# Second group's Q by seven half-size products, another order on VectorE, other pieces of the last FFN tile

### What is the reference?

```python
# src (8, 2048, 1024) float32; D = 1024, H = 8 heads of 128, attention inside blocks of 64 rows
q = (src @ Wq + bq).reshape(B, nb, bs, H, dk)      # k and v in the same way
scores = einsum('bnqhd,bnkhd->bhnqk', q, k) * dk ** -0.5
out = einsum('bhnqk,bnkhd->bnqhd', softmax(scores), v).reshape(B, S, D) @ Wo + bo
x = layernorm(src + out)
y = layernorm(x + einsum('bsi,oi->bso', x, sign(weight)))
```

### Which lines change?

Group 1's Q is made by two sets of the seven products as well; their order is that of `FIRST_Q`, which puts the products that need no sum first. Its sums of Wq (`t1` to `t4`) are made on VectorE between the evictions of group 0's K; the first two sums of x of group 1 move from GpSimd to VectorE, the third and fourth sums of Wk from VectorE to GpSimd, behind both Q sets and ahead of `softmax_out(0)` to `softmax_out(3)`. In all sets the two halves of the rows are now the first and the last two tiles of a group instead of even and odd blocks of 64. In VectorE's program, the `make_u2` and `c11` of set (q, 2, 0) stand ahead of `softmax_max(6)`, and `make_u3` ahead of `softmax_max(7)`. The last FFN tile is made in pieces of 384, 384 and 256 columns instead of 512, 384 and 128, and ScalarE's `normalize(LAST - 3)` stands ahead of `center(LAST)`.

```diff
-LAST_PIECES = [(0, 512), (512, 384), (896, 128)]
+LAST_PIECES = [(0, 384), (384, 384), (768, 256)]
...
-SETS = [(w, g, pair) for w, g in (("k", 1), ("q", 2), ("k", 2), ("q", 3), ("k", 3)) for pair in range(2)]
+SETS = [(w, g, pair) for w, g in (("q", 1), ("k", 1), ("q", 2), ("k", 2), ("q", 3), ("k", 3)) for pair in range(2)]
...
+FIRST_Q = [("p1", 1), ("p2", 0), ("p2", 1), ("p4", 0), ("p4", 1)]
+FIRST_Q += [(step, i) for i in range(2) for step in ("p6", "p7", "p5", "p3")]
...
     u = [("T", i) for i in range(8)] + [("QK", n) for n in range(15)]
-    u += [("X", 0), ("X", 1), ("QK", 15), ("Q1", 0)] + tiles_s(0)
-    u += [("Q1", 1), ("X", 2), ("X", 3)] + [("Q1", n) for n in range(2, 8)]
+    u += [("X", 0), ("X", 1), ("QK", 15), ("p1", 0)] + tiles_s(0) + [("X", 2), ("X", 3)]
+    u += [(step, i) for step, i in FIRST_Q]
...
         def x_block(g, k, b):
-            return xfm[g][:, k * 512:(k + 1) * 512].rearrange("p (a b n) -> p a b n", a=2, b=2)[:, :, b, :]
+            return xfm[g][:, k * 512 + b * 256:k * 512 + (b + 1) * 256]
...
+        def summed_x(g, i):
+            if g == 1:
+                return (dve_s, i) if i <= 2 else (gp_s, i - 2)
+            return gp_s, 4 * (g - 2) + 2 + i
+
+        def summed_weight(w, i):
+            return (gp_wk, i - 2) if w == "k" and i > 2 else (dve_w[w], i)
...
             k0(15)
-            q1(0)
+            step("p1", 0)
             group(scores, 0)
-            q1(1)
             transpose_cast(2)
             transpose_cast(3)
-            for u in range(2, 8):
-                q1(u)
+            for name, i in FIRST_Q:
+                step(name, i)
...
@@ scalar_program @@
             cast_evict(0)
+            keep_p1(0)
             keep_group(0)
-            q1_evict(0)
+            cast_evict(2)
+            keep_p1(1)
             exp(0)
-            cast_evict(2)
-            q1_evict(2)
             exp(1)
-            q1_evict(4)
-            q1_evict(6)
+            keep_p5(0)
+            keep_p5(1)
             v_evict(0)
             exp(2)
             v_evict(1)
...
             z_stats(LAST - 3)
+            normalize(LAST - 3)
             center(LAST)
-            normalize(LAST - 3)
...
@@ vector_program @@
-            for n in range(1, 14, 2):
+            for n in range(1, 8, 2):
+                qk_evict(n)
+            t1("q")
+            t2("q")
+            t3_wq()
+            t4_wq()
+            for n in range(9, 14, 2):
                 qk_evict(n)
             cast_evict(1)
             qk_evict(15)
+            softmax_max(0)
+            cast_evict(3)
+            s1_and_s2()
+            c11(0)
+            softmax_max(1)
+            c11(1)
+            make_u2(0)
+            make_u3(0)
+            c21(0)
+            softmax_max(2)
+            c12(0)
+            make_u2(1)
+            make_u3(1)
+            c21(1)
+            softmax_max(3)
+            c12(1)
+            t1("k")
+            t2("k")
             for t in range(GT):
-                softmax_max(t)
-            q1_evict(1)
-            cast_evict(3)
-            t1("k")
-            q1_evict(3)
-            t2("k")
-            softmax_sum(0)
-            q1_evict(5)
-            softmax_sum(1)
-            t3("k")
-            q1_evict(7)
-            t4("k")
-            softmax_sum(2)
-            softmax_sum(3)
-            t1("q")
+                softmax_sum(t)
             a_set("k", 1, 0)
             ao_evict(0)
-            t2("q")
             a_set("k", 1, 1)
             ao_evict(1)
-            t3("q")
             softmax_max(4)
             softmax_max(5)
             ao_evict(2)
+            i = SET["q", 2, 0]
+            make_u2(i)
+            c11(i)
             softmax_max(6)
+            make_u3(i)
             softmax_max(7)
-            t4("q")
-            a_set("q", 2, 0)
+            c21(i)
+            c12(i)
             softmax_sum(4)
...
@@ gpsimd_program @@
-            s1(1)
-            s2(1)
             s3(1)
             s4(1)
-            softmax_out(0)
-            softmax_out(1)
-            softmax_out(2)
-            softmax_out(3)
+            a_set("q", 1, 0)
+            a_set("q", 1, 1)
+            t3_wk()
+            t4_wk()
+            for t in range(GT):
+                softmax_out(t)
             a_set("k", 1, 0)
```

More of the change, by code:

```diff
@@ L200, in build_program @@
         d_yl = sem("d_yl")
-        pe_t, pe_x, pe_qk, pe_q1 = sem("pe_t"), sem("pe_x"), sem("pe_qk"), sem("pe_q1")
+        pe_t, pe_x, pe_qk = sem("pe_t"), sem("pe_x"), sem("pe_qk")
         pe_v, pe_s, pe_a, pe_o, pe_f = sem("pe_v"), sem("pe_s"), sem("pe_a"), sem("pe_o"), sem("pe_f")
         pe_step = {step: sem(f"pe_{step}") for step in STEPS}
-        act_t, act_x, act_qk, act_q1 = sem("act_t"), sem("act_x"), sem("act_qk"), sem("act_q1")
+        act_t, act_x, act_qk = sem("act_t"), sem("act_x"), sem("act_qk")
         act_p1, act_p5, act_sc, act_v = sem("act_p1"), sem("act_p5"), sem("act_sc"), sem("act_v")
@@ L210, in build_program @@
         act_nmr, act_y, act_half = sem("act_nmr"), sem("act_y"), sem("act_half")
-        dve_t, dve_x, dve_qk, dve_q1 = sem("dve_t"), sem("dve_x"), sem("dve_qk"), sem("dve_q1")
+        dve_t, dve_x, dve_qk = sem("dve_t"), sem("dve_x"), sem("dve_qk")
         dve_brt, dve_bcol, dve_set = sem("dve_brt"), sem("dve_bcol"), sem("dve_set")
+        dve_s, gp_wk = sem("dve_s"), sem("gp_wk")
         dve_w = {w: sem(f"dve_w{w}") for w in "qk"}
@@ L231, in evicted @@
                 return qk_evicted(i)
-            if stage in ("T", "X", "Q1"):
-                even, odd = {"T": (act_t, dve_t), "X": (act_x, dve_x), "Q1": (act_q1, dve_q1)}[stage]
+            if stage in ("T", "X"):
+                even, odd = {"T": (act_t, dve_t), "X": (act_x, dve_x)}[stage]
                 return (odd if i % 2 else even), i // 2 + 1
@@ L241, in x_block @@
         def x_block(g, k, b):
-            return xfm[g][:, k * 512:(k + 1) * 512].rearrange("p (a b n) -> p a b n", a=2, b=2)[:, :, b, :]
+            return xfm[g][:, k * 512 + b * 256:k * 512 + (b + 1) * 256]
         def x_half(g, kh, b):
-            return xfm[g][:, kh * 2048:(kh + 1) * 2048].rearrange("p (a b n) -> p a b n", a=8, b=2)[:, :, b, :]
+            return xfm[g][:, kh * 2048:(kh + 1) * 2048].rearrange(
+                "p (k n) -> p k n", k=4)[:, :, b * 256:(b + 1) * 256]
         def x_sum(g, i):
@@ L255, in w_block, with as_half @@
                 "p (k o) -> p k o", k=4)[:, :, fh * 512:(fh + 1) * 512]
+        def as_half(ap):
+            return ap.rearrange("p (k n) -> p k n", k=4)
+        def summed_x(g, i):
[4 more added lines that the diff above has]
+            return (gp_wk, i - 2) if w == "k" and i > 2 else (dve_w[w], i)
         def w_sum(w, i):
@@ L317, in k0 @@
                 mm.then_inc(pe_qk, 1)
[L319 to L332, removed]
             def product(name, i, x_of, w_of):
@@ L343, in product, with step @@
                 mm.then_inc(pe_step[name], 1)
-            def a_set(w, g, pair):
-                i = SET[w, g, pair]
+            def step(name, i):
+                w, g, pair = SETS[i]
                 def x_plain(kh, b):
@@ L351, in x_summed @@
                 def x_summed(j):
+                    e.wait_ge(*summed_x(g, j))
                     return lambda k: x_sum(g, j)[:, k * 256:(k + 1) * 256]
@@ L357, in w_summed, with a_set @@
                 def w_summed(j):
+                    e.wait_ge(*summed_weight(w, j))
                     return lambda k: w_sum(w, j)[:, k, :]
[L360 to L375, removed]
+                if name == "p1":
+                    if g >= 2:
+                        for j in range(GT):
+                            e.wait_ge(d_xT[(g - 2) * GT + j], 16)
+                    else:
+                        e.wait_ge(act_x, 1)
+                        e.wait_ge(dve_x, 1)
+                    product(name, i, x_plain(0, 0), w_plain(0, 0))
+                elif name == "p6":
+                    product(name, i, x_summed(2), w_summed(2))
+                elif name == "p2":
+                    product(name, i, x_plain(1, 0), w_plain(1, 0))
+                elif name == "p7":
+                    product(name, i, x_summed(3), w_summed(3))
+                elif name == "p5":
+                    e.wait_ge(dve_w[w], 1)
+                    product(name, i, x_summed(1), w_plain(0, 1))
+                elif name == "p4":
+                    if g == 1:
+                        e.wait_ge(act_x, 2)
+                        e.wait_ge(dve_x, 2)
+                    product(name, i, x_plain(1, 1), w_summed(4))
+                else:
+                    product(name, i, x_summed(4), w_plain(1, 1))
+            def a_set(w, g, pair):
+                for name in STEPS:
+                    step(name, SET[w, g, pair])
             def v(t):
@@ L393, in scores @@
                         e.wait_ge(*qk_evicted(n))
-                if j == 0 and g == 1:
-                    e.wait_ge(act_q1, 4)
```

(48 more changed lines are left out.)

### What did one profiled run look like?

How to read it: one execution, slowest core, us unless ns; L and a number is a source line. 1 busy time by engine, 2 the same in 40 slices (tenths; PEclk the granted TensorE clock), 3 DMA queues, 4 the chain that set the end, 5 groups by cost and what they waited for, 6 DMA issues and landing times.

```text
span 313.9 us, 6836 instructions; the slowest of 8 cores (310.1 to 313.9 us)
## 1 busy us (share of the span) xinstructions
PE 293.5 (94%) x2159; PEld 172.2 (55%) x2186; DVE 168.7 (54%) x372; ACT 179.2 (57%) x388; POOL 147.9 (47%) x139
## 2 busy tenths in 40 slices
PE   4899999999995999999999999999999999999991
PEld 1644368856773567766787544444444444444440
DVE  0423047946767455557645674665454545445554
ACT  0403049264253454255864877458777778598794
POOL 0950013966982155595556456623735444453000
PEclk9999999999996899999999999999999999999999
DMA  7999999981019501009959997998397877648335
GB/s 158 198 152 179 164 165 163 167 168 37 2 15 154 118 20 36 2 0 135 171 76 149 268 234 119 179 147 212 101 228 176 179 204 200 189 152 184 101 101 202
DMA packets 55314, 43.97 MB, mean 140 GB/s; under 512 B 43736, under 2 KB 43760, under 8 KB 55280
## 3 DMA queue, kind: packets, MB, share of 16 engines
q0 software_dynamic: 11584, 29.36, 44.6%
q1 hardware_dynamic: 43552, 13.91, 25.2%
q10 hardware_dynamic: 144, 0.26, 0.2%
HBM read 38.29 MB, written 8.39 MB: 149 GB/s over the span
## 4 chain that ended last, share of the span: by engine, by line
PE 81%; DMA 9%; issue 3%; DVE 3%; POOL 3%; ACT 0%; DVEq 0%; ACTq 0%; SPq 0%; POOLq 0%
PE pb L341 19%; PE pb L384 18%; PE pb L432 18%; PE pb L446 17%; DMA wk_sb<-wk 7%; PE pb L328 5%; DMA ao<-x 2%; PE pb L419 2%; POOL wq_sb L1150 1%; POOL wk_sb L1150 1%; PE pb L406 1%; PE pb L314 1%; DVE smax L883 1%; PE pb L288 1%; DVE k_fm L954 1%
## 5 line engine op out<-in xcount | busy, mean ns | idle before, releaser
L446 PE MATMUL pb<-wk_sb,xsum 128*128 128x512 bf16 (+2 forms) x259 | 57.1, 372 | 0.3
L384 PE MATMUL pb<-wv_sb,xfm 128*128 128x512 bf16 x243 | 56.0, 384 | 1.1 <-issue 0.5
L432 PE MATMUL pb<-wq_sb,ao 128*128 128x512 bf16 x188 | 42.9, 379 | 0.4 <-issue 0.3
L446 PEld LDWEIGHTS pb<-wk_sb,xsum 128*128 128x128 bf16 x264 | 25.6, 98 | 30.0
L384 PEld LDWEIGHTS pb<-wv_sb,xfm 128*128 128x128 bf16 x256 | 25.1, 99 | 28.3 <-issue 1.6
L617 ACT CAST v_tm<-pb 128x512 bf16<-128x512 f32 x32 | 18.1, 582 | 36.7 <-PE pb L384 36.7
L1208 POOL TENSOR_TENSOR pn<-pexp,rden 128x512 bf16<-128x512 bf16 x16 | 18.5, 1158 | 28.3 <-DVE rden L903 28.2
L432 PEld LDWEIGHTS pb<-wq_sb,ao 128*128 128x128 bf16 x192 | 18.5, 98 | 21.9
L631 ACT ACTIVATE pexp<-ao,nmx 128x64 bf16<-128x64 f32 x96 | 24.2, 341 | 1.2 <-POOL pn L1208 1.2
L1198 POOL TENSOR_TENSOR u<-u,p 128x512 f32<-128x512 f32 x10 | 12.7, 1270 | 20.8 <-DVE u L864 13.6
L910 DVE TENSOR_TENSOR ao<-pb,bcol 128x512 bf16<-128x512 f32 x24 | 15.4, 684 | 13.1 <-PE pb L419 13.1
(11 more groups left out here) (146 smaller groups left out, 570.0 us busy)
## 6 DMA issues: line engine op xcount, KB each, us to landing
stg<-x POOLq DMA_DIRECT2D x12, 256.0 KB, 14.7
tq<-x POOLq DMA_DIRECT2D x6, 512.0 KB, 10.7
tk<-x POOLq DMA_DIRECT2D x6, 512.0 KB, 7.4
y<-tq POOLq DMA_DIRECT2D x6, 512.0 KB, 3.3
y<-tk POOLq DMA_DIRECT2D x5, 512.0 KB, 3.2
ao<-x SPq DMA_DIRECT2D x4, 512.0 KB, 7.9
wq_sb<-wq POOLq DMA_DIRECT2D x8, 256.0 KB, 11.0
wk_sb<-wk POOLq DMA_DIRECT2D x8, 256.0 KB, 19.3
```

What stands on the lines that cost most here:

```text
L384: mm = e.matmul(bank[:, :], xfm[g][:, k * 512 + j * 128: k * 512 + (j + 1) * 128], wv[:, k * D + hf * 512: k * D + (hf + 1) * 512], start= ...
L432: mm = e.matmul(bank[:, :], ao[t][:, k * 128:(k + 1) * 128], wo[:, k * D + hf * 512: k * D + (hf + 1) * 512], start=(k == 0), stop=(k == K ...
L446: mm = e.matmul(bank[:, 0:wide], cT[t % NCT][:, k * 128:(k + 1) * 128], swt[:, k * D + at: k * D + at + wide], start=(k == 0), stop=(k == ...
```

### What were the times without the change?

| | before |
|---|---|
| time, median of 3 runs | 314.93 us (314.25 to 315.74) |
| the profiled execution's own time | 316.03 us |
| its span, slowest core (core 0) | 313.9 us |
| spans of the 8 cores | 310.1 to 313.9 us |
| mean granted TensorE clock of the cores | 0.986 to 0.995 |
| TensorE busy | 293.5 us (94%) |
| ScalarE busy | 179.2 us (57%) |
| VectorE busy | 168.7 us (54%) |
| GpSimd busy | 147.9 us (47%) |

### What happened to the run time?

The edit cost 1.4% of the run time.

The changed kernel took 318.49 us (median of 4 runs, 317.41 to 320.42) against 314.59 us before in the same comparison: a ratio of 1.0142, 95% interval 1.009 to 1.0195. It is slower by about 3.9 us. All ratios here leave out an execution in which cores of one die ran at a lower clock than the others, or that took over 1.5% longer than the fastest: one of the kernel before (317.92 us) and one with all sums of Wk on VectorE (358.13 us).

What follows compares the result with a forecast made beforehand. TensorE, busy 94% of the span, was taken to bound the kernel through its work and waits. Terms -6.2 + 5.4 - 0.4 gave -1.2 us; with possible clock loss, near zero: 314.9 us, range 311.3 to 318.3.

Steps and rivals of the forecast that it cites:

- the chain of waits behind GpSimd: Wk's third and fourth sums on GpSimd delay softmax_out, ScalarE's third exponential, V eviction and keep_p1; next K set 5.4 us later.
- The delay of the next K set: Group 1's next K set starts at 83.6 instead of 78.18 us, 5.4 us later, behind keep_p1 ending near 81.4 us.
- The Q stage itself gains nothing: In group 1's Q, the last product waits about 2 us for a bank VectorE frees late, against 1.7 us fewer matmuls.
- The removed wait: TensorE's 3.2 us idle for Wq's fourth sum in a Q set, plus lower clock behind it: up to 6 us returned.
- 2.8 us of lower clock: After the wait for Wq's fourth sum, TensorE ran at 1.2 GHz until the V tile ended; about 2.8 us lost.
- -6.2 us: The gain entered in the sum, beside 5.4 us added for the later K set and 0.4 us less.
- 2 us or so on some cores: Possible cost of the clock falling once more after the new idle pieces, stated after the sum of -1.2 us.
- new waits of 1.4, 2.9 and 0.8 us: New TensorE idle pieces that may lower the clock once more, 2 us or so on some cores.
- The prediction's own way to the other side: GpSimd's Wk sums run at 3 us per 1,024 columns and the clock falls: 319 us; slower overall had chance 0.31.
- The tail: Other last pieces at the kernel's end let VectorE start earlier: an estimated 0.4 us less.

### Why was the prediction wrong?

The prediction had the chain of waits behind GpSimd right, the Q stage too cheap and the clock on one side of the balance only. Its sum was -1.2 us, "near zero" with some new cost of the clock, so 314.9 us with a range up to 318.3 us; 318.49 us was measured, 3.9 us more than the kernel before.

**The main cause.** The change puts two sums of Wk, 4.06 us each on GpSimd, ahead of the normalization of group 1's first softmax tile. ScalarE's third exponential waits for that one, and behind it in ScalarE's order stand the V eviction and the first eviction of the next K set, whose banks TensorE needs. That gives waits of 0.94, 2.44 and 0.36 us on a core with a full clock, and the 1.2 GHz level behind them on most cores. With only these two sums back on VectorE, where each took 1.22 us, the ratio to the kernel before fell from 1.0142 to 0.9974: 1.7%, more than the whole loss.

**The delay of the next K set, predicted at 5.4 us.** It was 6.6 us on cores with a full clock (83.74 against 77.18 us, group 0's K ending within 0.04 us on both): 2.2 us from the Q stage ahead of it and 4.4 us behind that. The chain through GpSimd and ScalarE came out as forecast, and near it in time: exponential at 75.69 us (75.4 forecast for the normalization it waits for), K set at 83.74 us (83.6 forecast). That nearness is partly luck. The forecast took its time before (78.18 us) from a core that had been late since group 0's K, against 77.18 us on one that was not, which made its difference 1.0 us too small; and it had GpSimd's sums begin at about 65.5 us and take 4.3 us each, and on a core that was not late they began at 66.53 us and took 4.06 us.

**"The Q stage itself gains nothing", with a wait of about 2 us.** It lost: TensorE waited 0.73 us for the second sum of x and 3.09 us for a bank. The smaller Q saves 1.7 us of matmuls, and the V tiles start 2.2 us later. VectorE is full there, and its second sum of x took 2.42 us, for which the prediction had no term. The bank is the one that `c21(1)` frees: putting `c12(0)` behind `c21(1)` took 0.8 us off the wait, putting `softmax_max(2)` there too a further 1.4 us.

**The removed wait, predicted at up to 6 us.** This was nearly right: the kernel before with nothing but the fourth sum of Wq made earlier took 309.12 us, 4.9 us less than the kernel before. Its cores, with late weights taken off (below), come to about 306.2 us, where the full-clock cores of the kernel before come to 309.8 to 310.1 us and the one with the longest stretch at the lower level to 312.8 us. So the wait was worth 3.6 to 3.9 us, and the clock up to 3 us on top.

**The step that failed is the clock.** The sum took back 2.8 us of lower clock in full, as part of its -6.2 us (the two pieces it names, 3.2 and 2.8 us, make 6.0), and left the new cost outside, as "2 us or so on some cores", of which the forecast of no change holds 1.2 us. Yet it had itself forecast new waits of 1.4, 2.9 and 0.8 us in the K set, more in sum than the one it removed, and 2 us in the Q stage. What the profiled executions show, with each core's span cut by how much later than 39.3 us the seventh product of group 0's K starts on it, so that late weights drop out: before, the three cores at full clock come to 309.8 to 310.1 us and the other five to 311.2 to 312.8 us; after, the one core at full clock comes to 312.6 us and the other seven to 313.1 to 315.0 us. The lower clock cost up to 3 us before and up to 2.4 us after. The refund was paid and taken again. With nothing for the clock, 6.6 us for the K set and 0.6 us for the tail, the prediction's own sum gives -3.2 + 6.6 - 0.6, or +2.8 us, and the full-clock cores became 2.5 to 2.8 us longer.

The measured 3.9 us leave 1.1 to 1.4 us beyond that. The interval of the ratio, 2.8 to 6.1 us, reaches down to 2.8 us, and in the profiled execution late weights alone put the slowest core 5.0 us behind, so this rest is not traced to a cause. Putting the two sums of Wk back on VectorE removed the whole loss, so late weights are not its main cause.

The prediction's own way to the other side, 319 us, came within about 0.5 us of the result with one of its two reasons: the clock did fall, but GpSimd's sums took 4.06 us and not 6 us.

**The tail, predicted at 0.4 us less**, gave about 0.6 us, read from rows: from TensorE's last matmul to the last statistics it is 2.2 us before and 1.5 us after. No run took the other pieces back alone.

So the worth of the parts: the early sum of Wq is the gain. The changed kernel with all sums of Wk on VectorE and with `c12(0)` and `softmax_max(2)` behind `c21(1)`, its waits down to 0.36 us in the K set and at most 0.94 us in the Q stage, had a ratio of 0.9858 (0.9803 to 0.9912); the kernel before with only the early sum had 0.9856 (0.9827 to 0.9885). Each is against the kernel before on its own chip. Seven products for group 1's Q earned nothing that shows, even with most of their waits away.

**The ports behind the long VectorE rows.** In the changed kernel with all sums of Wk on VectorE and `c12(0)` behind `c21(1)`, VectorE's second sum of x (2.42 us, against 0.69 us for its first) ended 0.55 us after GpSimd's sum had ended, and an instruction on 8 columns, 0.17 us elsewhere, took 0.99 us and ended with GpSimd's. The Trainium skill, "SBUF — State Buffer", section "SBUF: two separate sides", says that VectorE and GpSimd share a pair of ports as an exclusive lock: a VectorE instruction with two inputs in SBUF (against a GpSimd one that reads SBUF) or in a two-port mode, and any GpSimd instruction, keeps it for its whole length if it comes first, and the other waits. The trace agrees: the loser's row is stretched to the other's end, 1.7 us in the one case and 0.8 us in the other. By that rule a small VectorE instruction that needs the pair is dear behind a long GpSimd one. That the lock is what stretches these rows was read from their ends; no run took GpSimd's sum away.

### What carries over to other kernels?

Before work is moved to a slower, half-idle engine, follow what already stands behind it in that engine's order, and then what stands behind that in the next engine's: 8.1 us put ahead of a 1 us instruction on GpSimd left ScalarE idle for 8.9 us and made TensorE wait 3.7 us in three places. Price the lower clock on both sides of the balance: a removed wait gives it back, a new wait of 2 to 3 us takes it again on most cores, and the slowest core counts. Here 1.7 us fewer matmuls by seven products bought nothing, as VectorE had no room for the extra sums and additions; the gain lay in one wait, and moving the one instruction behind it was enough. And compare a time forecast from rows with the same rows of a core that starts the stage as late.

### What was not expected of the hardware?

The lower clock is not the same on all cores for the same waits. With TensorE's waits of 0.73 and 2.32 us in the Q stage, five of eight cores fell to the lower level between 56 and 70 us and three did not; with 0.45 to 0.73 and 0.94 us none of eight did. With 0.73 and 3.1 us it was three of eight in the changed kernel and seven of eight in the one with all sums of Wk on VectorE, where every engine's program is the same up to that wait. In the kernel before, one wait of 3.2 us brought five of eight down. A clock row of one core therefore doesn't show what a wait costs the slowest of eight.
